# Attention with a running maximum read from PSUM, a step later, and longer lags between its engines

### What is the reference?

```python
theta = conv1x1(x, theta_w, theta_b).reshape(B, DI, N)      # B = 8, DI = 128, N = 3136
phi = conv1x1(x, phi_w, phi_b).reshape(B, DI, N)
g = conv1x1(x, g_w, g_b).reshape(B, DI, N)
scores = jnp.einsum('bdn,bdm->bnm', theta, phi) * DI ** (-0.5)
p = jax.nn.softmax(scores, axis=-1)
t = jnp.einsum('bdm,bnm->bdn', g, p).reshape(B, DI, H, W)
out = conv1x1(t, out_w, out_b)
...
return out + x
```

### What does the change do?

The maximum no longer reads the ring's slot but the PSUM buffer, one step after the copy; the first tile of each chunk is now copied into tmax from PSUM, so every tile has one instruction there. A PSUM buffer is therefore free for new scores only after both the copy and the maximum, and the scores wait for both. ScalarE copies first and then computes an exponential. Exponentials run two steps behind the subtraction (before: one), weightings and additions 34 steps behind the scores (before: 32), and the ring has 40 slots (before: 38). The reduction and the spreading of the maxima move one step later.

```diff
-SUB_LAG, EX_LAG, AV_LAG = 29, 30, 32
-RING = 38
+SUB_LAG, EX_LAG, AV_LAG = 30, 32, 34
+RING = 40
...
-            mx_s = rated("mx_s", (NM - 1) * NC)
+            mx_s = rated("mx_s", TILES)
...
                 def scores(b, i):
                     c, m = divmod(i, NM)
                     pe.wait_ge(cp_s, done(TILES, b, i - 3))
+                    pe.wait_ge(mx_s, done(TILES, b, i - 3))
...
-                    pe.wait_ge(mx_s, done((NM - 1) * NC, b, added(c, NM - 1)))
+                    pe.wait_ge(mx_s, done(TILES, b, c * NM + NM - 1))
...
-                        if m == 3 and 0 < c <= NC:
+                        if m == 4 and 0 < c <= NC:
                             maxima_spread(b, c - 1)
                         if i == TILES:
                             pe.wait_ge(a_load, 16 * b + 32)
-                            pe.wait_ge(cp_s, done(TILES, b, TILES - 1))
+                            pe.wait_ge(mx_s, done(TILES, b, TILES - 1))
...
                     for i in range(STEPS):
+                        if i < TILES:
+                            keep(b, i)
                         if 0 <= i - EX_LAG < TILES:
                             exponential(b, i - EX_LAG)
-                        if i < TILES:
-                            keep(b, i)
...
                 def largest(b, i):
                     c, m = divmod(i, NM)
-                    n = (NM - 1) * NC
+                    dve.wait_ge(cp_s, done(TILES, b, i))
                     if m == 0:
-                        return
-                    dve.wait_ge(cp_s, done(TILES, b, i))
-                    if m == 1:
                         dve.wait_ge(mt_mm, done_two(b * NC + c - 2))
-                        dve.tensor_tensor(tmax[:, c % 2, :], slot(i - 1), slot(i), ALU.max).then_inc(mx_s, 1)
+                        dve.tensor_copy(tmax[:, c % 2, :], pp[:, i % 3, 0:CH]).then_inc(mx_s, 1)
                     else:
-                        dve.wait_ge(mx_s, done(n, b, added(c, m - 1)))
-                        dve.tensor_tensor(tmax[:, c % 2, :], tmax[:, c % 2, :], slot(i), ALU.max).then_inc(mx_s, 1)
+                        dve.wait_ge(mx_s, done(TILES, b, i - 1))
+                        dve.tensor_tensor(tmax[:, c % 2, :], tmax[:, c % 2, :], pp[:, i % 3, 0:CH], ALU.max)\
+                           .then_inc(mx_s, 1)
...
-                        if i < TILES:
-                            largest(b, i)
-                        if m == 2 and 0 < c <= NC:
+                        if 0 < i <= TILES:
+                            largest(b, i - 1)
+                        if m == 3 and 0 < c <= NC:
                             maxima(b * NC + c - 1)
```

### Where does the old version spend its time?

One profiled execution on the slowest core, in us unless ns is written; L12 is line 12 of the kernel. 1 busy time (PEld: TensorE's weight loads), 2 busy tenths in 40 slices (PEclk: granted clock), 3 DMA queues, 4 the chain that ended last, 5 costly groups with the idle time before them and its releaser, 6 DMA issues. The chain is left out here.

```text
span 24972.6 us, 307792 instructions
## 1 busy us (share of the span) xinstructions
PE 21144.1 (85%) x65258; PEld 7273.4 (29%) x65258; DVE 21917.4 (88%) x14636; ACT 16895.6 (68%) x33153; POOL 21083.8 (84%) x11431
## 2 busy tenths in 40 slices
PE   7777777788888888888888888888888888888888
PEld 3333333222222222222222222222222222222223
DVE  5555555799999999999999999999999999999994
ACT  3433333577777777777777777777777777777776
POOL 3333333699999999999999999999999999999994
PEclk8988888888888888888888888888888888888888
DMA  0000000477777777777777777777777777777774
GB/s 26 22 16 18 18 18 18 101 154 153 155 153 153 153 153 155 154 154 153 154 153 154 154 154 154 154 153 153 154 154 153 155 154 154 153 153 154 154 154 132
DMA packets 2053029, 3205.43 MB, mean 128 GB/s; under 512 B 318984, under 2 KB 2044104, under 8 KB 2044240
## 3 DMA queue, kind: packets, MB, share of 16 engines
q1 hardware_dynamic: 2050896, 3182.72, 58.7%
HBM read 1402.39 MB, written 131.24 MB: 61 GB/s over the span
## 5 line engine op out<-in xcount | busy, mean ns | idle before, releaser
L1329 DVE TENSOR_TENSOR_SCAN hb<-ex,hb 128x898 f32<-128x898 f32 x7168 | 14183.3, 2012 | 422.4 <-ACT ex L1087 415.6
L1281 POOL TENSOR_TENSOR prod<-hb,wb 128x896 f32<-128x896 f32 x7168 | 13880.3, 1955 | 727.2 <-DVE hb L1329 341.0
L1087 ACT ACTIVATE ex<-wb,A 128x448 f32<-128x448 f32 x14340 | 8544.9, 629 | 3877.7 <-DVE hb L1329 3817.0
L1294 POOL TENSOR_TENSOR hb<-wb 128x896 f32<-128x896 f32 x2688 | 5608.5, 2086 | 0.0
L910 PE MATMUL y_ps<-prod,sum_n 128*32 128x448 f32 x28704 | 3678.4, 589 | 1589.5 <-POOL prod L1281 1575.8
L1339 DVE TENSOR_TENSOR hb<-wb,d_ps 128x1792 f32<-128x1792 f32 (+1 forms) x2689 | 4525.9, 1683 | 32.1 <-PE d_ps L895 30.5
L895 PE MATMUL d_ps<-bcs,sel_b 32*128 32x448 f32 x5378 | 3058.2, 651 | 684.1 <-DVE hb L1339 664.9
L611 POOL TENSOR_TENSOR acc<-acc,ring 128x448 f32<-128x448 f32 (+1 forms) x1288 | 1512.6, 1174 | 1806.4 <-ACT ring L553 1786.4
L650 DVE TENSOR_TENSOR tmax<-tmax,ring 128x448 f32<-128x448 f32 x1288 | 1329.9, 1033 | 1354.2 <-ACT ring L549 1324.8
L553 ACT ACTIVATE ring<-ring 128x448 f32<-128x448 f32 x1400 | 791.6, 575 | 1937.7 <-DVE ring L660 1937.7
L910 PEld LDWEIGHTS y_ps<-prod,sum_n 128*32 128x32 f32 x28704 | 590.6, 110 | 4466.8 <-POOL prod L1281 2893.8
(11 more groups left out here) (173 smaller groups left out, 23387.9 us busy)
## 6 DMA issues: line engine op xcount, KB each, us to landing
wb<-st SPq DMA_DIRECT2D x14368, 112.0 KB, 2.3
wb<-scratch_bc SPq DMA_DIRECT2D x3588, 336.0 KB, 5.8
scratch_bc<-bcs SPq DMA_DIRECT2D x898, 56.0 KB, 6.6
xc_pad<-scratch_xn SPq DMA_DIRECT2D x34, 841.0 KB, 10.3
xc_pad<-scratch_xn SPq DMA_DIRECT2D x34, 840.8 KB, 14.4
xg<-in_x SPq DMA_DIRECT2D x9, 3136.0 KB, 10.2
scratch_xn<-xnp SPq DMA_DIRECT2D x58, 464.0 KB, 3.3
xs<-scratch_xn SPq DMA_DIRECT2D x231, 116.0 KB, 2.6
```

The costliest lines, as they stand in the source:

```text
L1087: ins = act.activation(ex[:, s % 2, 512 * i + 63 * (1 - i):512 * i + 63 * (1 - i) + CH], wb[:, T.par(off), DL + g, :], ACT.Exp, scale=A[:, ...
L1281: pool.tensor_tensor(prod[:, s % 4, :, :], state(k)[:, g:g + 2, :], wb[:, T.par(), CN + k:CN + k + 1, :].to_broadcast([P, 2, CH]), ALU.mult)\
L1294: pool.tensor_tensor(state(k)[:, g:g + 2, :], wb[:, T.par(), DU + g:DU + g + 2, :], wb[:, T.par(), b:b + 1, :].to_broadcast([P, 2, CH]), A ...
L1329: dve.tensor_tensor_scan(o, a, o, 0.0, ALU.mult, ALU.add).then_inc(h_s, 1)
```

### What were the times without the change?

| | us |
|---|---|
| median of 3 runs | 24977.26 |
| lowest and highest | 24961.43 and 24984.17 |
| the profiled execution | 24974.58 |
| its span | 24972.6 |
| busy in it: PE, DVE | 21144.1, 21917.4 |
| busy in it: ACT, POOL | 16895.6, 21083.8 |
| mean granted TensorE clock | 0.878 |

### Faster or slower?

Change in run time: -5.7%.

The changed kernel takes 23546.44 us (median of 4 runs, 23542.70 to 23557.52) against 24969.92 before on the same chip: a ratio of 0.943, with a 95% interval of 0.9414 to 0.9446. Forecast were 23600 and a range of 23490 to 23850. The profiled execution's span is 23555.7 us, 1416.9 under that of before.

A forecast was written before the change was run, and what follows sets the result against it. A ScalarE-VectorE latency loop was taken as the bound; opened, TensorE sets 1.505 us a step. An image falls from 457.8 to 286.3 us, 171.5 less, times eight 1372, giving 23600; range 23490 to 23850.

The forecast's parts named there:

- The bound: Attention's score-tile steps: a latency loop of copy, maximum, subtraction and exponential between ScalarE and VectorE sets the 2.91 us period.
- The maximum from PSUM: VectorE's maximum in the attention: costs the subtraction's 0.61 us once it reads PSUM; the far end is 1.225.
- Rival A: GpSimd contention stays, the maximum still costs 1.225 us, VectorE bounds a step at 1.68: 195 us more, 23795; chance 0.08.
- The multiplication behind the reciprocal: VectorE's multiplication following the 2.95 us reciprocal in each chunk's chain: adds about 0.6 us, the subtraction's price.
- The added wait: Scores also wait for the maximum of tile i-3: fill step grows from 0.75 to 0.80 us, main part has 2.1 slack.
- The sum: One image from first to last copy of score tiles: 278.8 us without a stall, 286.3 with stalls, against 457.8 before.
- the stalls: TensorE's waits in each chunk's chain: 0.6 us at the reciprocal, 0.9 for residual, spread and squares; 7.5 an image.
- The fill and the four steps behind it: Image start: 30 score-only steps at 0.80 us, 2.6 for first maxima, then steps 30 to 33 without weighting at 1.2.
- The tail: Image's end after the last tile: two more weightings cost 1.5 us, cancelled by theta's idling shrinking from 1.56 to 0.2.
- B: The chain sets the pace: nine hand-offs a chunk each miss by half a step, 212 us more, 23815; chance 0.12.
- C: TensorE, busy throughout, is granted the lower 1.2 GHz clock and its products double: kernel 606 us slower, 25580; chance 0.04.
- D: The loop is only moved: the scores' wait on the maximum closes an equally long loop, 24970; chance 0.03.

### Why was the prediction right, and where not?

**The bound.** Right in the mechanism: two of the largest waits named each other, the step's parts added up to its period, and the lags alone took 91% of the gain (1296 of 1423 us). One reading was wrong. The two did not stand in the first places, but in the first and the third; between them stood GpSimd's addition waiting for the exponential, which hangs on the loop without being part of it:

```profile
POOL acc L611 <- ACT ring L553: 202.1, 113, 3.7
```

**One spare step.** The prediction gave the single lags no price of their own. The runs show that the exponential's second step and ScalarE's new order are not needed (23554.82 against 23549.34), and that the maximum's later step does a second thing which the prediction didn't name: it keeps VectorE ahead for the chain (23748.14 without it).

**The maximum from PSUM.** Right: 0.61 forecast, 0.619 on the mean. The Trainium skill ("VectorE: DVE Perf Modes", the section on the TRN2 errata) would have it 65 ns dearer than from SBUF (an estimate: 62 cycles at 0.96 GHz); measured are medians of 0.621 from PSUM and 0.625 from SBUF with small additions, so the measurement decides against the rule here. That the Trainium skill ("GPSIMD Engine Reference", Key points) names two SBUF inputs as the case of contention agrees with the runs whose maximum stayed in SBUF: 1.02 us beside full additions, 0.625 beside small ones. As a share of the gain the operand is 128 us. Rival A's 195 was for a VectorE that sets every step; that VectorE was not found.

**The multiplication behind the reciprocal.** Right by luck. It was priced at 0.6 like the subtraction, though it reads both operands from SBUF. In the changed kernel it starts just ahead of an addition and takes 0.625 us; where the additions fall earlier it takes 1.161 (the maximum in its old step) to 1.420 (the halved weighting).

**The added wait.** Right: 0.80 us a fill step forecast, 0.787 measured; in the main part only the reciprocal reaches it.

**The sum.** 286.3 us an image forecast, 279.5 measured. Most of the difference is the stalls, the term I had least for: 1.5 us a chunk were allowed; 45.35 - 44.6 = 0.7 were there, 0.39 of them behind the reciprocal (0.6 forecast), so the 0.9 allowed for residual, spread and squares was nearly three times too large. The fill and the four steps behind it, 31.5 forecast, took 29.4: the steps without weighting ran at 0.75 to 1.0 instead of 1.2. The tail, forecast even, grew by 1 us. Two slips in the working change nothing: 30 x 0.80 is 24.0 and not 24.1, and the range's lower end lies 50 us under 23540 and not 30.

**The rivals.** B, the chain as the pace, did not happen, but the halved weighting shows it waiting: the hand-offs that were early by little become the loss as soon as a step takes 1.13 us. C fell: the clock rose to 1.00 with the load. D fell: quiet steps are at 1.50.

### What carries over to other kernels?

When two of the largest waits of a profile name each other, add the durations around the circle: if the sum is the period, no engine is the bound, and one spare step anywhere in the circle can be worth more than any faster instruction. After that the next bound is work that can be counted, but a chain of hand-offs laid out in steps shrinks with the step, so place the work that others wait for ahead of an engine's wait for the newest tile. Price an edit by the steps that the loop really holds: steps that another wait sets shrink less or not at all.

### What did the runs show of the hardware?

Two things I had not expected. When a maximum with two SBUF operands and GpSimd's additions run against each other without pause, both are stretched: 1.02 us against 0.62 and 1.48 against 1.13, with a common period of 1.475 to 1.48; when they met once a step in the kernel before, VectorE alone paid, 1.23 us beside additions of 1.13. Which of the two pays went by which began first. The kernel before, then two rows of the changed kernel:

```profile
671.58 1.13 POOL L611 TENSOR_TENSOR acc<-acc,ring 128x448 f32<-128x448 f32 x1 [1.78 <-ACT ring L553]
...
519.07 0.62 DVE L672 TENSOR_TENSOR t<-tr,rden 128x448 f32<-128x448 f32 x1
...
519.17 2.73 POOL L612 TENSOR_TENSOR acc<-acc,ring 128x448 f32<-128x448 f32 x2 [0.37 <-ACT ring L554]
```

In the first the addition had started when the maximum began at 671.96: the addition kept its 1.13 us, and the maximum ended 0.48 us behind it. In the second the multiplication began 0.10 us ahead of the additions and kept its 0.62; the two additions took 2.73 us, where one alone takes 1.13.

And at an image's end, where a product took 1.86 us after 6.10 us of idling, work that was due anyway, put into the gap, went with a granted clock of 1.00 and products of 1.02 us.
